# Gathered rows of an expert block turned on SyncE's DMA queue instead of on TensorE, with the block loop written out

## What was changed

The rows of block j are turned by `dma_start_transpose` on SyncE's queue, from the ring of gathered rows to one of two buffers `xT`; `block_T` and `x_parts` are gone. SyncE issues the transpose of block j once its rows have landed and the first layer of block j-2 is done. The loads of experts 5 to 7 and the reports of loads are put between the first transposes. The loops of TensorE, VectorE and ScalarE are written out, and the word of the next four blocks is loaded before the third block of the four. The last block has split rows (`last_hT`) and a bank of PSUM (5) of its own, and VectorE splits it before it scales the block before.

```diff
-        xT = f.take(2 * D, F16).rearrange("p (s f n) -> p s f n", s=2, f=DT)
+        xT = f.take(2 * 2 * D, F16).rearrange("p (r s f n) -> p r s f n", r=2, s=2, f=DT)
+        last_hT = w1_lo[:, 1, :, :].rearrange("p f n -> p (f n)").rearrange("p (s f n) -> p s f n", s=2, f=FT)
-        H_BANK, Y_BANK = 1, 3
+        H_BANK, Y_BANK, LAST_Y_BANK = 1, 3, 5
...
-            for e in range(5, E):
-                expert_in(e)
-            experts_in(range(3, E))
+            def x_turn(j):
+                sp.wait_ge(x_in[j % XR], 16 * (j // XR + 1))
+                if j >= 2:
+                    sp.wait_ge(s["ex_h"], 2 * (j - 1))
+                sp.dma_start_transpose(xT[:, j % 2, :, :, :].rearrange("p s f n -> p (s f) n"), xb[:, j % XR, :]).then_inc(x_turned[j % 2], 16)
+
+            x_turn(0)
+            experts_in((3,))
+            x_turn(1)
+            expert_in(5)
+            experts_in((4,))
+            x_turn(2)
+            expert_in(6)
+            x_turn(3)
+            expert_in(7)
+            experts_in((5,))
+            x_turn(4)
+            experts_in((6,))
+            x_turn(5)
+            experts_in((7,))
+            for j in range(6, BLOCKS):
+                x_turn(j)
...
-                    pool.wait_ge(s["ex_T"], j + 1)
+                    pool.wait_ge(x_turned[j % 2], 16 * (j // 2 + 1))
...
-            with act.Fori(0, QUADS) as i:
-                e = experts_of(A, i)
+            ahead = experts_of(A, 0)
+            for i in range(QUADS):
+                e = ahead
                 for u in range(4):
+                    if u == 2 and i < QUADS - 1:
+                        ahead = experts_of(A, i + 1)
                     gelu(4 * i + u + 1, e[u + 1])
...
-            def x_parts(j):
-                dve.wait_ge(s["ex_T"], j + 1)
-                V.tensor_copy(xT.rearrange("p s f n -> p (s f n)"), xt_bank).then_inc(s["ex_x"], 1)
...
                     if not (last and u == 3):
-                        x_parts(j + 1)
+                        dve.wait_ge(s["ex_h"], 2 * j)
                         w1_low(j + 1, u % 2, e[u + 2])
-                    y_rows(j - 1, u % YR, e[u], not first)
-                    h_parts(j)
-                if last:
-                    y_rows(j, 4 % YR, e[4])
+                    if not (last and u == 3):
+                        y_rows(j - 1, u % YR, e[u], not first)
+                        h_parts(j)
+                    else:
+                        h_parts(j, last_hT)
+                        y_rows(j - 1, u % YR, e[u])
+                        y_rows(j, 4 % YR, e[4], bank=LAST_Y_BANK)
...
-            def block_T(j, place, loads, first=False):
-                pe.wait_ge(x_in[place], 16 * loads)
-                if not first:
-                    pe.wait_ge(s["ex_x"], j)
-                for q in range(2 * DT):
-                    last = M.transpose(xt_bank[:, q * P:(q + 1) * P], xb[:, place, q * P:(q + 1) * P], ident16[:])
-                last.then_inc(s["ex_T"], 1)
...
-                pe.wait_ge(s["ex_x"], j + 1)
+                pe.wait_ge(x_turned[j % 2], 16 * (j // 2 + 1))
...
-            def block_O(j, e, first=False):
-                if not first:
+            def block_O(j, e, first=False, last=False):
+                if not first and not last:
                     pe.wait_ge(s["y_sum"], j)
+                rows, bank = (last_hT, LAST_Y_BANK) if last else (hT, Y_BANK)
...
+                    if u == 2 and not last:
+                        ahead = experts_of(M, i + 1)
                     block_H(j, e[u + 1], (u + 1) % 2)
-                    if not (last and u == 3):
-                        block_T(j + 1, (u + 2) % XR, i + (u + 2) // XR + 1)
                     block_O(j - 1, e[u], first and u == 0)
...
-            with pe.Fori(1, QUADS - 1) as i:
-                quad(i, experts_of(M, i))
-            quad(QUADS - 1, experts_of(M, QUADS - 1), last=True)
+            for i in range(1, QUADS - 1):
+                e = quad(i, e)
+            quad(QUADS - 1, e, last=True)
```

More of the change, by code:

```diff
@@ L91, in sem @@
             return ctx.enter_context(nc.semaphore(name))
-        ARENA = 195328 // 2
+        ARENA = 196352 // 2
         arena = sb("arena", [P, ARENA], F16)
@@ L233, in build @@
         O_BANK = (6, 7)
-        xt_bank = ps[:, 0, 0:D].bitcast(F16)
         ynT_ps = [ps[:, b, 0:D].bitcast(F16) for b in (4, 5, 1, 2)]
-        H_BANK, Y_BANK = 1, 3
+        H_BANK, Y_BANK, LAST_Y_BANK = 1, 3, 5
         glog_ps = ps[:, 3, 0:T * E].rearrange("p (t e) -> p t e", e=E)
@@ L253, in build @@
             jcmp_ready jexp_ready jmin_ready block_expert_ready route_ints route_consts
-            base_scale_ready base_bias_ready base_ready yn_stored base_stored b2_loaded experts_ready ex_T ex_x ex_w ex_h gelu_done ex_h_hi ex_h_lo ex_o
+            base_scale_ready base_bias_ready base_ready yn_stored base_stored b2_loaded experts_ready ex_w ex_h gelu_done ex_h_hi ex_h_lo ex_o
             y_sum ys_ready mixed""".split()
@@ L258, in build @@
         x_in = [sem(f"x_in{r}") for r in range(XR)]
+        x_turned = [sem(f"x_turned{r}") for r in range(2)]
         expert_loaded = [sem(f"expert_loaded{e}") for e in range(E)]
@@ L998, in w1_low, with h_parts @@
                               ).then_inc(s["ex_w"], 1)
-            def h_parts(j):
+            def h_parts(j, hT=hT):
                 for half in range(2):
@@ L1008, in h_parts, with y_rows @@
                     V.scalar_tensor_tensor(lo, src, S_H, hi, ALU.mult, ALU.subtract).then_inc(s["ex_h_lo"], 1)
-            def y_rows(j, place, e, ring_used=True):
+            def y_rows(j, place, e, ring_used=True, bank=Y_BANK):
                 if ring_used:
@@ L1014, in y_rows @@
                 dve.wait_ge(s["ex_o"], j + 1)
-                V.scalar_tensor_tensor(yb[:, place, :], ps[:, Y_BANK, 0:D], 1.0 / (S_H * S_W), sl(b2bc, e),
+                V.scalar_tensor_tensor(yb[:, place, :], ps[:, bank, 0:D], 1.0 / (S_H * S_W), sl(b2bc, e),
                                        ALU.mult, ALU.add).then_inc(s["y_sum"], 1)
@@ L1020, in quad @@
             def quad(i, first=False, last=False):
-                e = experts_of(V, i, 6)
+                nonlocal ahead
+                e = ahead
                 for u in range(4):
                     j = 4 * i + u + 1
+                    if u == 2 and not last:
+                        ahead = experts_of(V, i + 1, 6)
                     if not (last and u == 3):
-                        x_parts(j + 1)
+                        dve.wait_ge(s["ex_h"], 2 * j)
                         w1_low(j + 1, u % 2, e[u + 2])
-                    y_rows(j - 1, u % YR, e[u], not first)
-                    h_parts(j)
-                if last:
-                    y_rows(j, 4 % YR, e[4])
+                    if not (last and u == 3):
[5 more added lines that the diff above has]
+                        y_rows(j, 4 % YR, e[4], bank=LAST_Y_BANK)
             V.memset(dve_credit[:, 1:2], 0.0).then_inc(s["ex_h_lo"], 2)
@@ L1038, in _ @@
             w1_low(0, 0, e[0])
-            x_parts(0)
             for a in range(2):
@@ L1043, in _ @@
                                     gate_s[:, a, k, :].unsqueeze(2).to_broadcast([P, T, BLOCKS]), ALU.mult).then_inc(s["block_gate_ready"], 1)
-            x_parts(1)
             w1_low(1, 1, e[1])
@@ L1050, in _ @@
             h_parts(0)
+            ahead = experts_of(V, 0, 6)
             quad(0, first=True)
-            with dve.Fori(1, QUADS - 1) as i:
+            for i in range(1, QUADS - 1):
                 quad(i)
@@ L1256, in block_H @@
                                          lambda a: w1_part(e, place, a, k, ft),
-                                         lambda b: xT[:, b, k, :], k == 0, k == DT - 1)
+                                         lambda b: xT[:, j % 2, b, k, :], k == 0, k == DT - 1)
                     last.then_inc(s["ex_h"], 1)
-            def block_O(j, e, first=False):
-                if not first:
+            def block_O(j, e, first=False, last=False):
+                if not first and not last:
                     pe.wait_ge(s["y_sum"], j)
+                rows, bank = (last_hT, LAST_Y_BANK) if last else (hT, Y_BANK)
                 for ft in range(FT):
@@ L1265, in block_O @@
                         pe.wait_ge(s["ex_h_lo"], 2 * j + ft // 4 + 3)
-                    last = three(ps[:, Y_BANK, 0:D], lambda a: hT[:, a, ft, :],
+                    done = three(ps[:, bank, 0:D], lambda a: rows[:, a, ft, :],
                                  lambda b: w2_s[b][:, bass.ds(e, 1), ft, :].rearrange("p e n -> p (e n)"), ft == 0, ft == FT - 1)
-                last.then_inc(s["ex_o"], 1)
+                done.then_inc(s["ex_o"], 1)
             def quad(i, e, first=False, last=False):
+                ahead = None
                 for u in range(4):
                     j = 4 * i + u + 1
+                    if u == 2 and not last:
+                        ahead = experts_of(M, i + 1)
```

(15 more changed lines are left out.)

## What the kernel has to compute

```python
def reference(x, adj, Wq, Wk, Wv, Wout, Wg, bg, W1, b1, W2, b2):
    xn = layernorm(x)                               # (1354, 256), 8 heads of 256
    a = einsum('hnd,hmd->hnm', q, k) / 16 + 2 * adj # masked where adj == 0, softmax
    x = x + (a @ v, heads side by side) @ Wout
    xn = layernorm(x)
    top, idx = top_k(xn @ Wg + bg, 2)               # two of 8 experts
    h = gelu(einsum('td,edf->etf', xn, W1) + b1)    # 256 -> 1024
    y = einsum('etf,efd->etd', h, W2) + b2          # 1024 -> 256
    return x + xn + sum of the two chosen y, weighted by softmax(top)
```

## Baseline

| | us |
|---|---|
| median of 3 runs | 1091.34 (1088.2 to 1094.69) |
| the profiled execution | 1091.05 |
| its span | 1089.2 |
| TensorE matmuls busy | 1035.6 (95%) |
| VectorE busy | 696.0 (64%) |
| ScalarE busy | 448.2 (41%) |
| GpSimd busy | 320.9 (29%) |
| matmuls of `three` (L1064), all stages | 714.5 |
| mean granted clock of TensorE | 0.98 of full |

### One profiled run, no edit

The page is one execution under the profiler, slowest core; times in us unless marked ns, Lnnn a source line. Parts: engine busy times, 40 slices in busy tenths (PEclk is TensorE's granted clock), DMA queues, the critical chain, the costliest instruction groups (busy, mean ns, idle before and its releaser), DMA issues.

```text
span 1089.2 us, 24632 instructions
## 1 busy us (share of the span) xinstructions
PE 1035.6 (95%) x9746; PEld 828.1 (76%) x9747; DVE 696.0 (64%) x1259; ACT 448.2 (41%) x690; POOL 320.9 (29%) x226
## 2 busy tenths in 40 slices
PE   5998999999999999999999999999999957999996
PEld 5765886788679766977797779767967736998995
DVE  6899557655764566457646764676566685766674
ACT  5454334333433443344434443454344462333431
POOL 0000063215322532252226023602410002544442
PEclk9999999999999999999999999999999967999998
DMA  9665627762866387647763765477356699223321
GB/s 349 239 107 96 136 78 151 140 136 94 149 138 125 105 145 134 134 112 128 149 142 90 142 136 136 99 156 130 96 156 107 114 376 360 48 46 48 48 40 24
DMA packets 287452, 145.36 MB, mean 133 GB/s; under 512 B 256544, under 2 KB 276246, under 8 KB 286208
## 3 DMA queue, kind: packets, MB, share of 16 engines
q1 hardware_dynamic: 277184, 119.66, 49.5%
q0 software_dynamic: 10176, 24.39, 8.8%
HBM read 56.96 MB, written 23.61 MB: 74 GB/s over the span
## 4 chain that ended last, share of the span: by engine, by line
PE 86%; DVE 6%; DMA 4%; issue 2%; ACT 1%; SPq 0%; POOLq 0%; POOL 0%; DVEq 0%; ACTq 0%
PE ps L1064 58%; PE ps L1150 17%; PE ps L1154 9%; DMA arena<-arena 2%; DVE arena L735 1%; DVE arena L758 1%; ACT arena L552 1%; DMA out_dram<-arena 1%; DVE arena L745 1%; PE ps L1237 1%; DVE arena L796 1%; DMA arena<-yn_rows_dram,arena 1%; DVE arena L781 1%; DVE arena L779 0%; DMA arena<-in_x_dram 0%
## 5 line engine op out<-in xcount | busy, mean ns | idle before, releaser
L1064 PE MATMUL ps<-arena 128*128 128x169 f16 (+7 forms) x6570 | 714.5, 269 | 15.6 <-issue 4.6
L1064 PEld LDWEIGHTS ps<-arena 128*128 128x128 f16 (+1 forms) x6570 | 529.8, 99 | 181.5 <-issue 11.9
L1150 PE MATMUL ps<-arena 128*128 128x256 f16 (+1 forms) x1936 | 225.9, 273 | 0.4 <-DMA arena<-arena 0.4
L570 ACT ACTIVATE arena<-arena,shift 128x1354 f32<-128x1354 f32 x88 | 125.4, 1425 | 231.5 <-DVE arena L758 202.7
L1150 PEld LDWEIGHTS ps<-arena 128*128 128x128 f16 (+1 forms) x1936 | 188.9, 98 | 26.1 <-issue 0.7
L745 DVE CUSTOM_DVE_ANT_0 arena<-ps,arena 128x1354 f32<-128x1354 f32 x88 | 137.8, 1565 | 95.7 <-PE ps L1064 61.3
L758 DVE TENSOR_TENSOR arena<-arena 128x1354 f16<-128x1354 f32 x88 | 151.7, 1724 | 53.7 <-DMA arena<-arena 29.4
L552 ACT ACTIVATE arena<-ps 128x676 f16<-128x676 f32 (+5 forms) x139 | 102.6, 743 | 197.4 <-PE ps L1064 196.2
L473 POOL TENSOR_TENSOR arena<-arena,wscale 128x1024 f32<-128x1024 f32 x32 | 61.2, 1912 | 408.1 <-DMA arena<-in_L_ffn_W_dram 329.4
L796 DVE SCALAR_TENSOR_TENSOR arena<-ps,arena 128x678 f16<-128x678 f32 (+3 forms) x120 | 108.7, 915 | 103.1 <-ACT arena L552 103.0
L552 ACT ACTIVATE arena<-arena 128x1354 f16<-128x1354 f32 (+4 forms) x120 | 138.8, 1163 | 77.2 <-DMA arena<-arena 70.3
(11 more groups left out here) (137 smaller groups left out, 324.7 us busy)
## 6 DMA issues: line engine op xcount, KB each, us to landing
arena<-in_L_ffn_W_dram SPq DMA_DIRECT2D x32, 512.0 KB, 4.2
w_split_dram<-arena POOLq DMA_DIRECT2D x32, 512.0 KB, 5.1
arena<-w_split_dram SPq DMA_DIRECT2D x8, 2048.0 KB, 13.7
arena<-in_adj_dram SPq DMA_DIRECT2D x1, 4062.0 KB, 17.4
arena<-arena SPq DMA_TRANSPOSE x176, 3.8
arena<-in_L_gnn_Wk_dram SPq DMA_DIRECT2D x4, 512.0 KB, 6.6
arena<-in_L_gnn_Wq_dram SPq DMA_DIRECT2D x4, 512.0 KB, 9.1
arena<-in_L_gnn_Wv_dram SPq DMA_DIRECT2D x4, 512.0 KB, 12.1
```

Of the source, the lines that this page charges most:

```text
L570: A.activation(prob[:, 0:N], logits, ACT.Exp, bias=shift[:], scale=1.0 / HALF, accum_out=col(sums, t)).then_inc(s["exp_done"], 1)
L1064: last = M.matmul(dst, lhs(a), rhs(b), start=start and n == 0, stop=stop and n == 2)
L1150: last = M.matmul(out_ps, probT[0:k, i % 2, 0, c * P:(c + 1) * P], vo[0:k, b, c, :], start=c == 0 and b == 0, stop=False)
```

## A guess before measuring

It took TensorE alone to bound the kernel from about 917 to 1074 us. Terms of -6.2 - 1.5 - 1.9 + 1.2 = -8.4 us took 1091.34 to about 1083 us, range 1077 to 1089.5 us.

## Timing with the edit

About level: a run takes 0.41% less time than it did.

The changed kernel took 1086.85 us, the median of 20 runs (1083.92 to 1089.21), against 1091.32 us before (median of 20, 1087.7 to 1094.69). The ratio is 0.9959, with a 95% interval of 0.995 to 0.9969: about 4.5 us, or 0.4%, faster. The profiled execution has a span of 1084.3 us, against 1089.2 us.

The account below looks back on a forecast made before the run.

Parts of the forecast that it names:

- The removed transposes, 6.2 us: On TensorE's path: the transposes of gathered rows go, 28 times 0.22 us, about 6.2 us saved.
- The gaps between blocks of four, 1.5 us: TensorE's boundaries of four blocks: the register load only moves, the jump goes; 1.5 us saved, at best some 4 us.
- The end, 4 us less for TensorE of which 1.9 us arrive: Last 24 matmuls start at once, some 4 us; the last scatter waits for the one before, so about 1.9 us arrive.
- The start, 1.2 us lost: Block 0: DMA transpose lands in 2 to 3.5 us, against about 1.3 us for transpose and copy; 1.2 us lost.
- Later transposes hidden, also behind one expert load: Transposes after block 0's are issued about 7.9 us before they are needed, so they are hidden, also behind one expert load.
- the prediction's own way to the slower side: Transposes sharing DMA engines land late; half a microsecond's wait in 28 blocks adds 14 us, about 1097 us; slower: 0.09.

## Looking back

### Why the prediction's range held, and where its steps failed

The main cause of the outcome: leaving the transposes to the DMA queue took some 6 us off TensorE's row of matmuls, but the first block's transpose took 4.7 us to land with nothing to hide it, so that the first expert matmul came 3.5 us later. Of the rest, the three 2 MB loads of weights took 0.8 us by one late transpose, and longer gaps at the places where a word of experts is loaded another 0.8 us (2.0 us in all, against 1.2 us with the transposes on TensorE). What was left is too small for the times to show. With all blocks turned by TensorE and the rest of the change kept, the kernel took 0.9951 of the time before; the whole change took 0.9959. So what the whole change gained, 4.5 us, is what the written-out loops and the last block's own bank bring without it, with some 2 us either way by the intervals. With the three loads left out (their blocks used another expert's weights) and block 0 turned by TensorE, the DMA transposes of the other 28 blocks were worth 5.9 us: 0.9906 against 0.996 with all blocks on TensorE.

Point by point, the prediction (1083 us, 8.4 us faster; measured 1086.85 us, 4.5 us faster: inside the range of 1077 to 1089.5 us, with little more than half of the gain):

- *The removed transposes, 6.2 us.* Right in size. Without the three late loads, TensorE's stretch from the first to the last expert matmul was 160.4 us with blocks 1 to 28 turned by the DMA and 166.4 us with all turned by TensorE.
- *The gaps between blocks of four, 1.5 us.* About right in size. The six gaps summed to 3.9 us before and 2.0 us after, 1.9 us less. The reason given was only half right. I took 0.4 us of each gap as the load of the experts' word, which would stay; with the transposes on TensorE and the loops written out, each gap was 0.18 to 0.24 us, so the loads cost less than that. In the changed kernel the same gaps are 0.24 to 0.56 us, and what makes them longer was not tested.
- *The end, 4 us less for TensorE of which 1.9 us arrive.* Right. The last scatter has to wait for the landing of the one before it, and the time from the last matmul to the end grew from 8.2 to 10.4 us, which leaves 2.0 of 4.1 us. With the last block's bank alone put into the kernel before, it grew to 10.7 us.
- *The start, 1.2 us lost.* This step failed, by its size: 3.5 us by the two traces. I took 2 to 3.5 us for the landing of the first transpose, scaled down from 3.8 us for tiles of 128 x 1408, against 1.3 us for transpose and copy; even 3.5 us would have made only 2.2 us lost. It took 4.7 us. It took 5.0 us with nothing issued behind it in the queue until it had landed, and with the three loads left out the start was still 10.8 us from the first gather, against 6.8 us with block 0 on TensorE. With all terms as predicted but this one, the sum is -6.2 - 1.5 - 1.9 + 3.5 = -6.1 us, and the traces have 5.8 us from the first gather on. The interval of the measured gain, 3.4 to 5.5 us, holds neither, so some 1.6 us (6.1 less 4.5) stay unexplained.
- *Later transposes hidden, also behind one expert load.* This step failed as well, and in the changed kernel it cost little. A transpose is needed 7.9 us after issue. That of block 4, issued at 926.9 us behind a load issued at 922.9 us which took 11.6 us, took 8.9 us; it landed at 935.9 us, and TensorE, which had waited 0.76 us for it, went on at 936.1 us. That it was not more hangs on when the first load is issued. The changed kernel issues it 2.3 us ahead of TensorE's first expert matmul. With block 0 alone given back to TensorE, and likewise with the DMA transpose of block 0 kept but everything behind it held back until it had landed, that load came 1.1 us after the first matmul, and the waits before blocks 3 and 4 were 1.8 and 3.0 us in the one and 1.4 and 3.0 us in the other. So in the trace of the first the start fell by 3.9 us and the stretch grew by 4.5 us; by the times it took 0.994 of the time before, against 0.9959, and the intervals overlap. With the loads issued behind blocks 5, 7 and 9, waits of 1.4 to 2.0 us came there, the granted clock fell to 0.57 for the 4 us behind the first of them, and the whole gain was lost (1.0006). This was the prediction's own way to the slower side, priced for all 28 blocks; it came true for those that follow a load.

The forecast was off by 3.9 us. Of this, 2.3 us are the start. The late transpose of block 4, 0.8 us, was offset by gaps that shrank by 0.4 us more than forecast and by a wait of 0.34 us for VectorE that went with the transposes; it is the remaining 1.6 us that stay open. That the time stayed inside the range owes something to luck: the prediction had no term for a late transpose, and with the loads issued a few blocks later the same change gained nothing.

The Trainium skill, in DMA: Bandwidth & Descriptors, section Queues, rings and completion order, says that an engine takes the descriptors of a ring in the order in which they stand. The trace agrees: the load issued at 922.9 us landed at 934.5 us, and the transpose behind it at 935.9 us. The same page, in Issuing engines are not separate DMA queues, says that transfers started by different engines run on the same 16 DMA engines and interleave. The trace agrees that they share: the first scatter, from GpSimd's queue, took 9.4 us beside SyncE's loads, against a median of 4.3 us. It landed at 934.9 us, 0.5 us after the load; in two other kernels the first scatter landed 0.2 us after the last load. So a queue of its own did not shelter the scatter.

Left open: why the first transpose takes 4.7 to 5.0 us where the median is 3.2 to 3.3 us. The DMA engines were fully busy from 905 to 910 us in the changed kernel (share 1.05), with the store of the base rows and the gathers; that this is the cause was not tried. With the three late loads left out, the share in the same 5 us was 1.08 and the start no shorter, so these loads are not it. Leaving the loads out took away both their place in SyncE's queue and 6 MB of traffic, so which of the two delays the transposes is not shown: no run put the loads on another queue or cut them into pieces. Nor was the wait between the last two scatters removed alone.

### What to carry to other kernels

Work moved from the bounding engine to a DMA queue is free only where its latency is hidden: count the first use, where nothing hides it, by a landing measured next to the other traffic of that moment, and weigh leaving the first block on the engine. Ask for every bulk transfer in flight what it does to the small urgent transfer issued after it: behind 2 MB loads, transposes that otherwise took 3 us took 6 to 12 us, and moving the loads only moved the wait. And where two delays hide each other, take both away in one run before calling either free: block 0 back on TensorE gained 2.1 us on the changed kernel, leaving out the loads 1.1 us, both together 5.8 us, and only the last is clear of the noise.

### What the runs showed of the hardware

- SyncE needs about 1.2 us to issue one DMA transpose of 128 x 512 float16, and it lands 2.4 us at best and 3.2 to 3.3 us in the median after that issue began; a tile almost three times as wide (128 x 1408) took 3.7 to 3.8 us. Most of the time does not grow with the bytes.
- Small transfers issued after a 2 MB load landed shortly after it. With everything behind block 0's transpose held back until it had landed, the loads landed at 922.7, 929.8 and 936.2 us, the transposes issued behind them in the same queue at 923.4, 930.3 and 938.8 us, and the first scatter, from GpSimd's queue, at 936.4 us.
- A loop's boundary on TensorE cost 0.76 to 0.84 us with its jump and the load of a register word, and 0.39 to 0.40 us where the loop is entered or left. Written out, with the same load in the middle, it cost 0.18 to 0.24 us; in the kernels with DMA transposes the same place cost 0.23 to 0.81 us, for a reason that was not tested.
- The first 48 matmuls of the blocks took 4.46 to 5.30 us in all kernels whose trace was read there, against 2.85 us later. The granted clock was 0.50 (1.2 GHz) for most of them and 1.00 (2.4 GHz) from the second block on. It had been 0.50 already from 895 to 900 us, before TensorE was idle for 6 to 12 us:

```profile
905.00:910.00 5.00, 0.00 (x0) 0.00 (x0) 2.90 (x6) 0.00 (x0) 1.45 (x2) 0.50 1.05 260
910.00:915.00 5.00, 2.59 (x25) 2.60 (x26) 0.00 (x0) 0.00 (x0) 0.94 (x1) 0.50 1.05 296
915.00:920.00 5.00, 5.00 (x94) 4.97 (x92) 1.13 (x3) 2.29 (x8) 0.00 (x0) 0.75 0.60 220
920.00:925.00 5.00, 5.00 (x70) 4.73 (x68) 2.47 (x6) 2.29 (x8) 0.00 (x0) 1.00 0.93 321
```

These are stretches of 5 us of the changed kernel: busy time and count of TensorE, its weight loads, VectorE, ScalarE and GpSimd, then the granted clock, the DMA share and GB/s.

- Executions of one kernel differ in their mean granted clock, and the fastest had the highest. Of 24 executions of the kernel before, the four with a mean clock of 0.982 to 0.984 took 1087.2 to 1087.8 us, and the eight with 0.977 took 1092.6 to 1093.6 us.
